# Order of GpSimd's weight requests and of two VectorE copies in the expert blocks of a mixture-of-experts layer

### What does this kernel compute?

```python
x = x + layernorm(attention(layernorm(x)))       # windowed attention, first half of the kernel
t = rmsnorm(layernorm(x))                        # 2048 tokens per core
top_v, top_i = top_k(t @ gate_w + gate_b, 2)     # 8 experts, each token goes to 2
w = zeros.at[token, top_i].set(softmax(top_v))
for e in range(8):                               # mlp1_w[e] 1024 x 4096, mlp2_w[e] 2048 x 1024
    h = swiglu(t @ mlp1_w[e] + mlp1_b[e])        # clipped, h has 2048 columns
    acc += w[:, e] * (h @ mlp2_w[e] + mlp2_b[e])
x = x + layernorm(x0 + acc)                      # x0 is the layer's normed input
```

### What does the change do?

GpSimd's order of requests in a block b (nb = b + 1) changes in three places, and two copies of VectorE change places. (1) `wdn[1]` of block b is requested without a staged piece between it and `wupa[0]`; `stage(b, 0)` moves to the end of the iteration before, to the place that `stage_down(b)` had. (2) `stage_down(b)` moves to the place right behind the `wdn[1]` request. (3) The first bias half of the next block is requested ahead of `wupa[1]`. In step with this, VectorE copies up piece 2 home at u = 3 of the block before, and the down half home at u = 0 of the block.

```diff
             if nb < NB:
                 e.wait_ge(up_mm, b * U + 1)
                 fetch(wupa[0][:, :], wub_d, dni[:, NP * nb:NP * nb + 1], wb_most, up_in[0])
-                if b >= 1:
-                    e.wait_ge(c0_ok, b)
-                    stage(b, 0)
             if b >= 1:
                 e.wait_ge(dn_mm, b * U)
                 fetch(wdn[1][:, :], wdb_d, d1i[:, b:b + 1], d1_most, dn_in[1])
             if nb < NB:
+                if b >= 1:
+                    e.wait_ge(cd_ok, b)
+                    stage_down(b)
+                e.wait_ge(l_ok, b * U + 2)
+                bias(nb, 0)
                 e.wait_ge(up_mm, b * U + 2)
                 fetch(wupa[1][:, :], wub_d, dni[:, NP * nb + 1:NP * nb + 2], wb_most, up_in[1])
-                e.wait_ge(l_ok, b * U + 2)
-                bias(nb, 0)
                 if b >= 1:
                     e.wait_ge(c1_ok, b)
                     stage(b, 1)
...
                 e.wait_ge(l_ok, nb * U)
                 bias(nb, 1)
                 if nb + 1 < NB:
-                    e.wait_ge(cd_ok, nb)
-                    stage_down(nb)
+                    e.wait_ge(c0_ok, nb)
+                    stage(nb, 0)
         add_rows(NB - 1)
...
                 away, far = new * (NP * UW), new * (6 * UW)
-                dve_down_home(e, b + 1, far)
+                dve_home(e, b + 1, 0, away)
             if u == 0 and b >= 1:
-                dve_home(e, b, 0, away)
+                dve_down_home(e, b, far)
             if u == 1 and b >= 1:
                 dve_home(e, b, 1, away)
```

### What does the profiler show before the change?

The page is one execution under the profiler, slowest core; times in us unless marked ns, Lnnn a source line. Parts: engine busy times, 40 slices in busy tenths (PEclk is TensorE's granted clock), DMA queues, the critical chain, the costliest instruction groups (busy, mean ns, idle before and its releaser), DMA issues.

```text
span 1781.7 us, 29567 instructions; the slowest of 8 cores (1741.0 to 1781.7 us)
## 1 busy us (share of the span) xinstructions
PE 1471.8 (83%) x8168; PEld 741.7 (42%) x8168; DVE 1276.3 (72%) x2035; ACT 733.0 (41%) x1351; POOL 700.9 (39%) x558
## 2 busy tenths in 40 slices
PE   3777999999999874499797899989996989999900
PEld 1333454555555434244343444444443444444400
DVE  5656888888888743677575777868775778788657
ACT  1355677777777753122221222323222223233223
POOL 3000010000010100266554666757574666777325
PEclk9999999999999985699898999999998999999955
DMA  9999999999991798249796955394457883642393
GB/s 184 155 120 140 113 151 143 155 150 150 147 141 54 158 207 232 59 78 245 167 264 146 255 129 84 79 245 80 78 157 198 222 186 60 175 122 37 84 367 151
DMA packets 99882, 270.41 MB, mean 152 GB/s; under 512 B 46288, under 2 KB 52432, under 8 KB 92304
## 3 DMA queue, kind: packets, MB, share of 16 engines
q0 software_dynamic: 79840, 204.91, 63.1%
q1 hardware_dynamic: 18864, 63.48, 10.8%
q10 hardware_dynamic: 1024, 0.13, 0.1%
HBM read 993.82 MB, written 93.85 MB: 610 GB/s over the span
## 4 chain that ended last, share of the span: by engine, by line
PE 20%; DMA 18%; DVE 6%; DVEq 5%; issue 5%; POOL 5%; ACT 1%; POOLq 0%; ACTq 0%; SPq 0%
PE psU L1272 12%; DMA wall<-wdb,d1i 9%; PE psY L1298 6%; DMA b1bc<-b,b1i 6%; DMA b2bc<-b,b2i 3%; DVEq L1576 2%; DVE wall L1594 2%; POOL xtm L1141 2%; POOL wupa L1137 1%; DVE wall L1602 1%; POOL wall L1137 1%; DVEq L1549 1%; DVE gt L1547 1%; PE psV L1282 1%; DVEq L1592 1%
## 5 line engine op out<-in xcount | busy, mean ns | idle before, releaser
L1313 ACT ACTIVATE gt<-gt 128x512 f32<-128x512 f32 x156 | 98.5, 632 | 619.6 <-DVE gt L1547 619.6
L1298 PE MATMUL psY<-wall,hf 128*128 128x512 bf16 x1248 | 302.8, 387 | 55.3 <-DMA wall<-wdb,d1i 42.8
L590 DVE TENSOR_REDUCE mxv<-psS 128x1 f32<-128x512 f32 (+1 forms) x448 | 248.7, 572 | 77.8 <-PE psS L934 50.8
L1272 PE MATMUL psU<-wupa,xfm 128*128 128x512 bf16 x1248 | 286.3, 383 | 5.9 <-DMA wupa<-wub,dni 4.5
L1272 PE MATMUL psU<-wall,xfm 128*128 128x512 bf16 x1248 | 282.0, 379 | 10.6 <-DVE wall L1594 10.6
L785 ACT ACTIVATE attnT<-psTT 128x512 bf16<-128x512 f32 x448 | 221.4, 507 | 131.1 <-PE psTT L960 85.6
L1547 DVE TENSOR_TENSOR gt<-psU,b1bc 128x512 f32<-128x512 f32 x156 | 107.1, 686 | 172.3 <-PE psU L1272 101.5
L1298 PEld LDWEIGHTS psY<-wall,hf 128*128 128x128 bf16 x1248 | 121.8, 99 | 212.5 <-issue 75.1
L1594 DVE COPY wall<-wall 128x8192 bf16 x76 | 174.3, 2294 | 27.4 <-issue 27.0
L865 PE MATMUL psPP<-t1fm,wqk 128*128 128x512 bf16 x512 | 181.2, 392 | 2.6 <-DVE t1fm L574 2.1
L1272 PEld LDWEIGHTS psU<-wupa,xfm 128*128 128x128 bf16 x1248 | 120.0, 99 | 139.0 <-issue 12.5
(11 more groups left out here) (278 smaller groups left out, 2269.9 us busy)
## 6 DMA issues: line engine op xcount, KB each, us to landing
wub<-wua POOLq DMA_DIRECT2D x7, 4096.0 KB, 294.0
wdb<-wdn POOLq DMA_DIRECT2D x7, 2048.0 KB, 317.5
xln<-x SPq DMA_DIRECT2D x18, 512.0 KB, 14.2
zt<-xln SPq DMA_DIRECT2D x16, 512.0 KB, 13.6
x1b<-x SPq DMA_DIRECT2D x16, 512.0 KB, 15.2
zin<-zt SPq DMA_DIRECT2D x16, 512.0 KB, 10.8
y<-x1b SPq DMA_DIRECT2D x16, 512.0 KB, 2.6
xre<-x SPq DMA_DIRECT2D x14, 512.0 KB, 20.0
```

Source lines behind the costliest of these rows:

```text
L590: e.tensor_reduce(mxv[:, m:m + 1], psS[:, b0:b0 + w], AX.X, OP.max).then_inc(mx_ok, 1)
L1272: mm = e.matmul(psU[n % 2][:, g * 512:(g + 1) * 512], xfm[b % 2][:, kc * B:(kc + 1) * B], w[:, w0 + kc * 1024 + g * 512:w0 + kc * 1024 + ( ...
L1298: mm = e.matmul(psY[:, t * 512:(t + 1) * 512], hf[m % 2][:, c * B:(c + 1) * B], wdn[u // 2][:, u % 2 * DW + c * D + t * 512:u % 2 * DW + c ...
```

### How long did it take before?

| | |
|---|---|
| time, median of 3 runs | 1793.0 us (1788.62 to 1808.95) |
| profiled execution's own time | 1783.25 us |
| span of its slowest core (core 3) | 1781.7 us |
| spans of the eight cores | 1741.0 to 1781.7 us |
| mean granted TensorE clock, cores 0 to 3 / 4 to 7 | 0.940 / 0.936 |
| TensorE matmuls busy | 1471.8 us (83%) |
| VectorE busy | 1276.3 us (72%) |
| GpSimd busy | 700.9 us (39%) |
| GpSimd's DMA queue, packet time as a share of 16 engines' span | 63.1% |
| expert blocks, from the first up product to the last (core 3) | about 741 to 1662 us |

### What happened to the run time?

Slower: a run takes 1.2% more time than it did.

| | before | after |
|---|---|---|
| time, median | 1799.86 us (4 runs) | 1818.34 us (4 runs) |
| ratio after / before | | 1.0124, 95% interval 1.0063 to 1.0185 |
| span of the profiled execution, slowest core | 1781.7 us (core 3) | 1817.1 us (core 6) |
| expert blocks, first up product to last down product, mean of 8 cores | 944.8 us | 971.3 us |
| TensorE waits for the down half, mean of 8 cores | 30.1 us | 1.9 us |

The change made the kernel slower, by 1.24% as the ratio has it; the two medians alone are 1.0% apart. The median of before differs from the front's because one more run was taken beside the changed kernel. In some executions the cores of one die show a lower granted clock and the time is some per cent longer; these are left out of every ratio and of every mean over executions here.

A forecast was written before the change was run, and what follows sets the result against it. TensorE was taken to set the pace in the expert blocks, except where it waits for GpSimd's one DMA queue. The terms 9 + 5 - 6 = 8 us won gave 1785 us, range 1766 to 1800.

The forecast's parts named there:

- The queue holds the same bytes and ends at the same time: GpSimd's DMA queue, experts of three blocks: the wait only moves from the down product to the next block's second up product.
- The forecast had 9 us: Experts of three blocks: a down product and a transposition run before the wait, about 3 us of 12.6, three times.
- In the longer experts the remaining 5 us of waits go: Longer experts: TensorE's waits for the late down half outside the three long ones vanish, 5 us won.
- not 37: Three of TensorE's nine down-half waits, taken for the experts of three blocks: about 37 us of the 42.8.
- Requests that move nothing wait in the queue behind those that do: GpSimd's in-order queue: the next block's bias, the same expert's, came at 953.62, just behind the down half.
- The move of the wait from the down product to the second up product: Experts of three blocks: TensorE's wait of 12.6 us shifts to the next block's second up product.
- The bias ahead of the second up piece: Changes of expert: the second up piece lands behind the bias, costing about 6 us in seven changes.
- The prediction's one sentence on the other side: Empty requests wait longer; each change of expert pays 2 us plus 2 to 3 us: 1815 us; slower by over 1%: 0.12.

### Why was the prediction wrong?

It forecast 1785 us, a gain of 8 us; the kernel went from 1799.9 to 1818.3 us, ratio 1.0124 (1.0063 to 1.0185).

**The main cause.** The staged down piece is asked for later at the start of each longer expert, so the whole burst of weights ends later. On one core, at the start of one such expert, its request came 4.7 us after the first up product in the kernel before and 16.1 us after it in the changed one; the DMA engines' share fell to 0.00 in between; and what stood behind it in the queue came through after 38.9 us instead of 31.6. TensorE stood still for 7.79 us at the second up product of the next block, where the wait for the same burst had cost 2.37 us before. The second blocks of the three longer experts of that core, where this wait falls, took 97.1 us in sum instead of 72.9; that is 24 of the 36 us by which its expert blocks grew. With nothing but the two staged pieces and their copies exchanged, the kernel took 1.0123 times the time of before (1.0051 to 1.0196), as much as the whole change. With the whole change but the bias order it took 1.0096 (1.0060 to 1.0131). Moving the staged request alone, in the changed kernel, ahead of the down half left 1.0024 (0.9982 to 1.0067), and moving it behind the empty requests 1.0061 (1.0022 to 1.0100); by the mean of the eight cores' spans they left 0.6% and 0.5%, about half of the loss or less.

**The step that failed: "The queue holds the same bytes and ends at the same time".** It had been read from one stretch of an expert of three blocks, where the other staged piece fills the queue meanwhile; there it nearly held: on core 3 the waits of 11.29, 12.61 and 11.74 us (0.85 and 10.89) behind such first blocks became 10.12 (3.40 and 6.72), 8.38 and 10.55 (2.24 and 8.31). That is 6.6 us less in sum, and 2.3 us if idle times of 2.85 and 1.41 us at the same place, to which the trace gives no releaser, belong to them. The forecast had 9 us, and the three experts as a whole took 259.9 us instead of 253.7: nothing was won there. With the whole change but the bias order they took 249.6 us, so there the exchange won some 4 us and the bias order took it away, by one profiled execution each. In an expert of four blocks or more that other piece moves nothing in the first block. The queue then has nothing to do until the staged down piece comes, and that had moved back behind two events: VectorE's copy, which now stands behind the new expert's first addition, and the last down product of the old expert.

**"In the longer experts the remaining 5 us of waits go".** They grew. (The three long waits for the down half before were 34.8 us, not 37, so 8 us remained.) On core 3 the waits at three such starts were 7.20, 7.79 and 7.01 us in the changed kernel; before, the waits at the same places were 2.88 (1.69 and 1.19), 2.37 and 1.36 us. Over eight cores the mean of TensorE's waits for the down half and the up pieces went from 41.2 to 60.3 us. All waits of TensorE that the trace lists went from 69.5 to 86.8 us, and the expert blocks grew by 26.5 us, so some 9 us are TensorE's own work taking longer. That fits the clock: from 750 to 1650 us the granted clock was 0.97 before and 0.96 after (mean of eight cores). Waits of over 5 us for weights on core 3 went from three to six, and behind one the granted clock was at 0.50 (1.2 GHz), so that the next up product took 6.31 us where one at full clock takes 3.62.

**What was right.** Requests that move nothing wait in the queue behind those that do: in the changed kernel the next block's empty bias request, issued at 1191.87 us, ended VectorE's wait only at 1211.65. The Trainium skill, in "DMA: Bandwidth & Descriptors", section "SWDGE vs HWDGE vs iDMA", states that only one queue is allocated for the requests that GpSimd issues; the trace agrees, with one such queue that moved 204.91 of the 270.41 MB. The move of the wait from the down product to the second up product was right as well. The bias ahead of the second up piece was put at 6 us, which is neither confirmed nor excluded: alone it lengthened the expert blocks by 6.9 us in one profiled execution, while the kernel's time with it alone, 1.0022 (0.9973 to 1.0071), does not tell it from zero and the mean of the eight cores' spans rose by 1.0 us.

**What was given too little weight.** The prediction's one sentence on the other side, 1815 us with empty requests that wait longer behind the staged down piece, came close in its number and named the empty requests rightly. That it came so close is in part luck: it charged every one of seven changes of expert 4 to 5 us, where on core 3 the three longer experts lost 8 us each. It had no mechanism for "longer", because the start of the staged request against the first up product was not read at a longer expert. The kernel before's trace held it: 1167.46 against 1162.77 us, beside a down-half request at 1178.02 us, so the staged piece was in the queue over 10 us ahead of the down half.

### What carries over to other kernels?

In a queue where later requests wait for earlier ones, the time of an urgent request is not only its place: here a long prefetch did little harm where it started early, and the same prefetch put behind the urgent request left the queue idle first and then held up all that came after it. Before reordering requests, look for each one at the event that lets it be issued and at the DMA share of the stretch between, in every kind of iteration and not only the one with the longest wait. Ask of a buffer's copy home not only when the copy is used but also when it must free the buffer for the next fetch.

### What did the runs show of the hardware?

The two parts of the change did not add up. Bias first, alone, raised the mean of the eight cores' spans by 1.0 us. With the pieces exchanged and the staged request ahead of the down half it paid: 10.8 us over the kernel before with it against 20.4 without (ratios 1.0024 and 1.0123, whose intervals overlap a little). The likely reason, read at one start on one core, is that the bias then lands earlier and with it VectorE's copy and the staged request (11.3 instead of 14.1 us after the first up product).

The f32 piece that is cast on the way moved at 147 GB/s in two windows of the kernel after and at 205 to 229 GB/s in those of before at the start of the same expert, both with the DMA engines at a share of about 1. So the 7.3 us by which that burst ended later (38.9 against 31.6 us) are not all its late start. It is no difference of the two kernels: at another start in the kernel before, core 3, 1014 to 1018 us, the rate was 164 and 147 GB/s. What sets it was not tried. A bf16 piece moved at 336 GB/s. "DMA: Bandwidth & Descriptors" of the Trainium skill, section "Anatomy of one DMA", fits one transfer by 2.0 us plus its bytes at 436 GB/s, which makes an estimate of 6.8 us for a bf16 piece of 128 x 8192 elements, 4.8 us of it for the bytes; at the 336 GB/s of the trace the bytes take 6.2 us, so the trace is slower.
